# A threshold search in two stages over 16-bit integers in place of one over float32

### What does this kernel compute?

```python
cg = sinkhorn(gf)                                        # shares, all between 0 and 1
vals, idx = jax.lax.top_k(jnp.transpose(cg, (0, 2, 1)), m)   # m = 10000 // 8 = 1250
gate_values = (vals > 0.5).astype(x.dtype)
routed = xf[jnp.arange(h)[:, None, None], idx]
outputs = jnp.einsum('hmei,eio->hmeo', routed, experts)
```

### What does the change do?

The float32 bits of each share are cut into an upper and a lower half of 15 bits, each stored as int16. A first search of 15 rounds finds the upper half of the threshold. Then keys are made: the lower half where the upper half equals the one found, 32767 where it is greater, -1 where it is smaller. A second search of 15 rounds over the keys finds the lower half, and both halves are put together. Trial values are float32 numbers now and change by addition and subtraction. The count reads int16 and writes an int16 tile. GpSimd writes 16 bit values in place of 31.

```diff
--- before.py
+++ after.py
@@ -7,6 +7,7 @@
 F32R = mybir.dt.float32r
 BF16 = mybir.dt.bfloat16
 I32 = mybir.dt.int32
+I16 = mybir.dt.int16
 ALU = mybir.AluOpType
 ACT = mybir.ActivationFunctionType
 AX = mybir.AxisListType.X
@@ -37,6 +38,7 @@
 SINKHORN_ITERS = 8
 GATE_MIN = 1e-10
 FLOAT_BITS = 30
+HALF_BITS = 15
 BAND = P // EXPERTS
 BANDS = (NT + BAND - 1) // BAND
 GROUP = 8
@@ -430,6 +432,10 @@
         same_expert = sbr("same_expert", [P, P])
         same_int = sbr("same_int", [P, P], I32)
         at_least = sbr("at_least", [P, 1])
+        half_hi = work_t[:, 0:BANDS * P // 2].bitcast(I16)
+        half_lo = work_t[:, BANDS * P // 2:BANDS * P].bitcast(I16)
+        found_half = sbr("found_half", [P, 1])
+        found_int = sbr("found_int", [P, 2], I32)
         found_wide = sbr("found_wide", [P, P], I32)
         above = sbr("above", [P, NT, EXPERTS])
         tie = sbr("tie", [P, NT, EXPERTS])
@@ -455,11 +461,11 @@
         col_c = sbr("col_c", [P, EXPERTS])
         col_t = sbr("col_t", [EXPERTS, 1])
         col_diag = sbr("col_diag", [EXPERTS, EXPERTS])
-        bits = sbr("bits", [P, FLOAT_BITS + 1], I32)
+        bits = sbr("bits", [P, HALF_BITS + 1])
         found = sbr("found", [P, EXPERTS])
-        trial = sbr("trial", [P, 1], I32)
-        next_trial = sbr("next_trial", [P, 1], I32)
-        too_high = sbr("too_high", [P, 1], I32)
+        trial = sbr("trial", [P, 1])
+        next_trial = sbr("next_trial", [P, 1])
+        too_high = sbr("too_high", [P, 1])
         zeros_r = sbr("zeros_r", [P, NT])
         zero_rb = sbr("zero_rb", [P, EXPERTS * 3 * BLOCKS], BF16)
         place_hot = sbr("place_hot", [P, 2, GROUP, P], BF16)
@@ -475,6 +481,8 @@
         past_end = sbr("past_end", [P, 1])
 
         x_tok = sbr("x_tok", [P, SLOTS, D])
+        split = x_tok[:, 0:2, :].rearrange("p s d -> p (s d)")[:, 0:BANDS * P].bitcast(I32)
+        seen = x_tok[:, 2, 0:BANDS * P // 2].bitcast(I16)
         y_tok = sbr("y_tok", [P, SLOTS, D])
         tT_hi = sbr("tT_hi", [P, 2, D], F32R)
         tT_lo = sbr("tT_lo", [P, 2, D], F32R)
@@ -924,9 +932,9 @@
             pool.memset(ones_b[:], 1.0)
             pool.memset(zeros_r[:], 0.0)
             pool.memset(zero_rb[:], 0.0)
-            for b in range(FLOAT_BITS):
-                pool.memset(bits[:, b:b + 1], 1 << (FLOAT_BITS - 1 - b))
-            pool.memset(bits[:, FLOAT_BITS:FLOAT_BITS + 1], 0)
+            for b in range(HALF_BITS):
+                pool.memset(bits[:, b:b + 1], float(1 << (HALF_BITS - 1 - b)))
+            pool.memset(bits[:, HALF_BITS:HALF_BITS + 1], 0.0)
             pool.memset(prob_all[:, NT:BANDS * BAND, :], -1.0)
             pool.iota(same_int[:], pattern=[[0, BAND], [1, EXPERTS]], base=EXPERTS * P, channel_multiplier=-1)
             pool.tensor_copy(before_b[:], before[:])
@@ -2140,9 +2148,13 @@
             dve.tensor_scalar(same_int[:], same_int[:], EXPERTS - 1, None, ALU.bitwise_and)
             dve.drain()
             dve.tensor_scalar(same_expert[:], same_int[:], 0.0, None, ALU.is_equal)
-            dve.tensor_copy(trial[:], bits[:, 0:1])
             dve.wait_ge(share_done, SHARES + 1)
-            dve.tensor_copy(prob_t[:], ps[0][:, 0:BANDS * P])
+            dve.tensor_scalar(prob_t[:], ps[0][:, 0:BANDS * P], 0.0, None, ALU.max)
+            dve.drain()
+            dve.tensor_scalar(split, prob_t[:].bitcast(I32), HALF_BITS, None, ALU.logical_shift_right)
+            dve.drain()
+            dve.tensor_copy(half_hi, split)
+            dve.tensor_scalar(prob_t[:].bitcast(I32), prob_t[:].bitcast(I32), (1 << HALF_BITS) - 1, None, ALU.bitwise_and)
             dve.drain()
 
             def low_quarter(n):
@@ -2151,17 +2163,40 @@
                 dve.wait_ge(ew_hi_done, e + 1)
                 dve.tensor_tensor(ew_lo[:, e, k, :], ew_raw[:, e, k, :], ew_hi[:, e, k, :].bitcast(F32), ALU.subtract).then_inc(ew_lo_done, 1)
 
-            for b in range(FLOAT_BITS):
-                dve.tensor_scalar(work_t[:], prob_t[:], trial[:, 0:1].bitcast(F32), 0.0, ALU.is_ge, ALU.add, accum_out=at_least[:])
-                dve.drain().then_inc(share_ready, 1)
-                dve.tensor_tensor(next_trial[:], trial[:], bits[:, b + 1:b + 2], ALU.bitwise_xor)
-                low_quarter(b)
-                dve.wait_ge(share_done, SHARES + 2 + b)
-                dve.scalar_tensor_tensor(too_high[:], ps[3][:, 512:513], float(TOPK), bits[:, b:b + 1], ALU.is_lt, ALU.mult)
-                dve.drain()
-                dve.tensor_tensor(trial[:], next_trial[:], too_high[:], ALU.bitwise_xor)
-                dve.drain()
-            dve.tensor_copy(found_wide[:], trial[:, 0:1].to_broadcast((P, P))).then_inc(share_ready, 1)
+            def search(keys, first):
+
+                dve.tensor_copy(trial[:], bits[:, 0:1])
+                dve.drain()
+                for b in range(HALF_BITS):
+                    dve.tensor_scalar(seen, keys, trial[:, 0:1], 0.0, ALU.is_ge, ALU.add, accum_out=at_least[:])
+                    dve.drain().then_inc(share_ready, 1)
+                    dve.tensor_tensor(next_trial[:], trial[:], bits[:, b + 1:b + 2], ALU.add)
+                    low_quarter(first + b)
+                    dve.wait_ge(share_done, SHARES + 2 + first + b)
+                    dve.scalar_tensor_tensor(too_high[:], ps[3][:, 512:513], float(TOPK), bits[:, b:b + 1], ALU.is_lt, ALU.mult)
+                    dve.drain()
+                    dve.tensor_tensor(trial[:], next_trial[:], too_high[:], ALU.subtract)
+                    dve.drain()
+
+            search(half_hi, 0)
+            dve.tensor_copy(found_half[:], trial[:])
+            dve.tensor_scalar(found_int[:, 0:1], trial[:], 1.0, None, ALU.mult)
+            dve.drain()
+
+            dve.tensor_scalar(split.bitcast(F32), half_hi, found_half[:, 0:1], float(1 << HALF_BITS), ALU.is_gt, ALU.mult)
+            dve.tensor_scalar(prob_t[:], prob_t[:].bitcast(I32), 1.0, None, ALU.add)
+            dve.drain()
+            dve.scalar_tensor_tensor(prob_t[:], half_hi, found_half[:, 0:1], prob_t[:], ALU.is_equal, ALU.mult)
+            dve.drain()
+            dve.scalar_tensor_tensor(half_lo, prob_t[:], -1.0, split.bitcast(F32), ALU.add, ALU.add)
+            dve.drain()
+            search(half_lo, HALF_BITS)
+            dve.tensor_scalar(found_int[:, 0:1], found_int[:, 0:1], HALF_BITS, None, ALU.logical_shift_left)
+            dve.tensor_scalar(found_int[:, 1:2], trial[:], 1.0, None, ALU.mult)
+            dve.drain()
+            dve.tensor_tensor(found_int[:, 0:1], found_int[:, 0:1], found_int[:, 1:2], ALU.bitwise_or)
+            dve.drain()
+            dve.tensor_copy(found_wide[:], found_int[:, 0:1].to_broadcast((P, P))).then_inc(share_ready, 1)
             for n in range(FLOAT_BITS, EXPERTS * KD):
                 low_quarter(n)
             dve.wait_ge(share_done, SHARES + 2 + FLOAT_BITS)
```

### What does the profiler show before the change?

One profiled execution on the slowest core, in us unless ns is written; L12 is line 12 of the kernel. 1 busy time (PEld: TensorE's weight loads), 2 busy tenths in 40 slices (PEclk: granted clock), 3 DMA queues, 4 the chain that ended last, 5 costly groups with the idle time before them and its releaser, 6 DMA issues.

```text
span 3151.5 us, 52415 instructions
## 1 busy us (share of the span) xinstructions
PE 2741.9 (87%) x18191; PEld 2595.5 (82%) x18193; DVE 2241.9 (71%) x5798; ACT 1119.6 (36%) x2044; POOL 1478.6 (47%) x1473
## 2 busy tenths in 40 slices
PE   8999999489999999999999458998999995118998
PEld 8999999389999999999999457888888885117776
DVE  6887785567766666666665458888888885886662
ACT  2222222233333333333332134555555553102332
POOL 6760122674343444444210565666766621006776
PEclk9999999699999999999999678999999997559999
DMA  3343453234344343434442235566655655006887
GB/s 112 122 136 130 136 155 121 79 110 110 106 125 117 111 121 105 121 105 118 115 116 81 70 107 156 177 187 190 189 182 185 187 184 178 0 0 126 140 140 130
DMA packets 219825, 400.30 MB, mean 127 GB/s; under 512 B 95782, under 2 KB 96054, under 8 KB 219552
## 3 DMA queue, kind: packets, MB, share of 16 engines
q1 hardware_dynamic: 139152, 261.57, 26.1%
q0 software_dynamic: 80400, 135.28, 19.6%
HBM read 290.33 MB, written 145.82 MB: 138 GB/s over the span
## 4 chain that ended last, share of the span: by engine, by line
PE 55%; DVE 19%; issue 7%; POOL 7%; DVEq 6%; DMA 3%; ACT 2%; POOLq 1%; ACTq 0%; SPq 0%
PE ps L1275 10%; PE ps L1277 9%; PE ps L1276 9%; PE ps L1238 3%; PE ps L1240 3%; PE ps L1239 3%; PE ps L1302 3%; DVE act_lo L1896 2%; DVE gathered L1884 2%; POOL src_att L844 2%; POOL dst_att L844 2%; POOL out_dram L966 2%; DVE msg_lo L1861 1%; DVEq L1865 1%; PE ps L1316 1%
## 5 line engine op out<-in xcount | busy, mean ns | idle before, releaser
L1275 PE MATMUL ps<-w_hi,act_hi 128*128 128x344 f32 x1896 | 620.3, 327 | 0.0
L1277 PE MATMUL ps<-w_hi,act_lo 128*128 128x344 f32 x1896 | 606.0, 320 | 0.0
L1276 PE MATMUL ps<-w_lo,act_hi 128*128 128x344 f32 x1896 | 605.5, 319 | 0.0
L844 POOL DMA_INDIRECT near_h<-h_rows,src_ok x158 | 162.8, 1030 | 564.9 <-DVEq L1865 525.5
L844 POOL DMA_INDIRECT src_att<-att_rows,src_ok x316 | 308.2, 975 | 166.7 <-issue 95.6
L844 POOL DMA_INDIRECT dst_att<-att_rows,dst_ok x316 | 344.4, 1090 | 88.5 <-issue 88.5
L1289 PE MATMUL ps<-fc_hi,act_hi 128*128 128x256 f32 (+1 forms) x1264 | 368.7, 292 | 0.0
L1290 PE MATMUL ps<-fc_lo,act_hi 128*128 128x256 f32 (+1 forms) x1264 | 368.0, 291 | 0.0
L1291 PE MATMUL ps<-fc_hi,act_lo 128*128 128x256 f32 (+1 forms) x1264 | 366.4, 290 | 0.0
L1055 ACT ACTIVATE act_hi<-ps 128x1024 fp32r<-128x1024 f32 x158 | 161.2, 1021 | 576.6 <-PE ps L1302 569.9
L1275 PEld LDWEIGHTS ps<-w_hi,act_hi 128*128 128x128 f32 x1896 | 357.8, 189 | 1.5
(11 more groups left out here) (392 smaller groups left out, 6201.0 us busy)
## 6 DMA issues: line engine op xcount, KB each, us to landing
own<-h_rows SPq DMA_DIRECT2D x158, 512.0 KB
h_rows<-h_out SPq DMA_DIRECT2D x79, 512.0 KB, 3.0
h_rows<-result SPq DMA_DIRECT2D x79, 512.0 KB
x_in<-in_x_dram SPq DMA_DIRECT2D x78, 256.0 KB
x_plus<-in_x_dram SPq DMA_DIRECT2D x78, 256.0 KB
out_dram<-result SPq DMA_DIRECT2D x40, 256.0 KB, 2.7
xn_rows<-result SPq DMA_DIRECT2D x40, 256.0 KB, 4.1
out_dram<-bias_row SPq DMA_DIRECT2D x38, 256.0 KB, 3.9
```

Of the source, the lines that this page charges most:

```text
L844: pool.indirect_dma_start(out=to, out_offset=None, in_=rows_of, in_offset=bass.IndirectOffsetOnAxis(ap=index, axis=0), bounds_check=end, o ...
L1275: pe.matmul(cols, act_hi[:, g % 2, a], w2_hi[:, k, w], start=(k == 0), stop=False)
L1276: pe.matmul(cols, act_hi[:, g % 2, a], w2_lo[:, k, w], start=False, stop=False)
L1277: mm = pe.matmul(cols, act_lo[:, g % 2, a], w2_hi[:, k, w], start=False, stop=(k == KH - 1))
```

### How fast was the old version?

| What | Before |
|---|---|
| Median of three runs | 3148.76 us (3148.06 to 3152.65) |
| The profiled execution's own time | 3153.27 us |
| Span of the profiled execution | 3151.5 us |
| Busy in the span | PE 87%, DVE 71%, ACT 36%, POOL 47% |
| Search, 2717 to 2785 us of the span: DVE busy | 58.7 of 68 us |
| The same stretch: PE busy, granted clock | 18.4 of 68 us, 0.50 |
| The same stretch: ACT, POOL and DMA | none |

### Did it help?

The kernel needs nearly the same time, 0.23% more.

| What | Before | After |
|---|---|---|
| Median | 3148.76 us | 3155.86 us |
| Runs, lowest to highest | 19, 3144.61 to 3154.3 us | 19, 3150.89 to 3162.3 us |
| Ratio, 95% interval | 1 | 1.0023, 1.0015 to 1.003 |
| Span of the profiled execution | 3151.5 us | 3152.2 us |
| The search, from the start of the shares' copy out of PSUM (where TensorE's results land) to the start of the threshold's | 67.46 us | 73.13 us |

The kernel became slower by 0.23%, 7.1 us by the medians, and the interval says 4.7 to 9.4 us. The two profiled executions differ by 0.7 us only. Single executions of one kernel scatter over more than the whole effect, so the spans can't be compared here, but stretches within them can.

A forecast was written before the change was run, and what follows sets the result against it. VectorE alone was taken to pace the threshold search, its 30 rounds unchanged. Added operations of 5.8 us less 0.5 us on GpSimd gave 5.3 us more, hence 3154 us, range 3142 to 3157 us.

The forecast's parts named there:

- within 0.2%: Whole kernel: the outcome given the highest chance, 0.55, with the time staying within 0.2% of before.
- the range: Whole kernel: 3142 to 3157 us around the predicted 3154 us.
- the mechanism: Threshold search: accumulation keeps the 16-bit count at float32 pace, so rounds stay as they are and added operations cost time.
- this step: Count in the search: float32 gets no faster pace with accumulation, so 16-bit gets none; the opposite would save 10 or 15 us.
- The round was VectorE's alone: Search round of 2.16 us: TensorE's sum is hidden behind ew_lo, so a shorter count shortens every round one for one.
- 1.8 us before round 1: Way into the search: a shift, a copy, a mask, the first trial value and three gaps, overlaps taken off.
- 3.4 us between the halves: Between the two searches: two small copies, two one-source and two two-source operations and a trial value.
- 0.6 us at the end: End of the search: three small operations added on the path.
- The saving on GpSimd: Start of the routing, where VectorE waits for GpSimd: 15 constants fewer, 15/30 of 1.07 us, so 0.5 us less.
- the slower side: Whole kernel: slower by over 0.2%, chance 0.25, since the added operations lie only 1 us short of that bound.

### Why was the prediction right, and which size was off?

The forecast was 5.3 us more (3154 us, 0.17%), most likely within 0.2% of before. Measured were 3155.86 us and 0.23% more, interval 0.15% to 0.30%. The direction, the range and the mechanism held. The outcome judged likeliest, "within 0.2%", was just missed by the measured ratio, and as the interval lies on both sides of 0.2%, the runs don't settle which side it is.

- **The count gains nothing from 16-bit data, because it accumulates. This is the main cause.** It took 879 ns over 640 float32 values before and 879 ns over 640 int16 values after, and a round 2.16 us both times. The forecast had left the 30 rounds as they were, and this step rested on an indirect reading: the accumulating float32 count was slower (879 ns) than a plain float32 operation (482 ns over 632 elements), and what held for float32 was taken to hold for 16 bits. Of that difference 59 ns turned out to be the count's operand, which is a number per partition in place of a constant. A run with ten forms of the comparison showed it outright: with the accumulated output 879 ns for float32, bf16 and int16, without it 553, 386 and 386 ns. Per element that is 1.04 ns with and 0.26 ns without, for int16. The Trainium skill, VectorE: DVE Perf Modes, The perf-mode tier table, gives a plain operation with a scalar four elements a cycle on bf16 data in SBUF and two on float32. The plain forms here agree: int16 took as long as bf16, and float32 167 ns more over 640 elements, another 0.26 ns an element, so float32 took twice int16's time for each. That table doesn't speak of accumulation, and taken for the count it would have promised a gain that the trace denies.
- **The round was VectorE's alone, so a faster count would have paid.** With the accumulated output left out of the changed kernel (its counts and thresholds are then zero; the stretch behind the search stayed as long, 350.8 against 352.2 us) the round fell to 1.65 us, the search by 15.6 us, and the kernel to 3136.45 us, 0.41% under before (0.27% to 0.56%). The int16 rounds would thus have won, had the count been able to use the faster pace, even with the 30 reads of the accumulator (83 ns each, 2.5 us) that went with it.
- **What the change adds is the loss.** Forecast were 1.8 us before round 1, 3.4 us between the halves and 0.6 us at the end. The traces have 2.69 - 0.93 = 1.76 us, 3.66 - 0.25 = 3.41 us and 0.76 - 0.24 = 0.52 us: 5.69 us, and the search as a whole grew by 5.67 us.
- **The added operations alone do it.** Put into the kernel before, where nothing reads their results, they made the search 6.1 us longer (0.3 us of it a pause in one round, of which the kernel before has one fewer), and the kernel 1.0014 times as long (1.0004 to 1.0025). Four times over they made the search 22.5 us longer and the kernel 1.0054 times as long (1.0039 to 1.007).
- **The saving on GpSimd was 0.5 us, as forecast.** The bit values took 1.07 us before and 0.57 us after, and VectorE's wait for GpSimd at the start of the routing fell from 10.99 to 10.44 us. In the kernels with the added operations, which have the old constants, it was 10.71 and 10.94 us.
- **The term that was off: the total.** The traces account for 5.67 - 0.55 = 5.1 us; the medians say 7.1 us. The interval, 4.7 to 9.4 us, holds 5.1, and no further cost was found in the traces. The stretch behind the search varied from 350.8 to 355.7 us between single executions of five kernels, in no order with the search, so the 2 us may be scatter. In the three kernels run several times beside it, the median came out 1.3 to 2.8 us below what search and constants account for, here 2.0 us above, so the residue has both signs. It was not resolved. The forecast lay 1 us under the bound of 0.2%, and the chance of 0.25 for the slower side was small for that distance.

### What carries over to other kernels?

Before data are narrowed for VectorE's sake, look at the form of the instruction that is to gain. If the profile names it CACHE_REDUCE, with an accumulator read (DVE_READ_ACCUMULATOR) behind it, its time here went by the number of elements and not by their type, and narrower data bought nothing. What can be bought is fewer elements, or a form without the accumulated output if something else can add up; the work of preparing the narrow data is then weighed against that. A single-core effect of a few us in 3150 is read from stretches within the traces, and for a small effect on a noisy total the suspected work is best multiplied.

### What did the runs show of the hardware?

- One instruction has a plain and an accumulating form with different paces: over 640 int16 elements 386 and 879 ns, over 320 elements 303 and 546 ns. The accumulating one doesn't change with the type (int16, bf16, float32: 879 ns each over 640 elements). A separate read of the accumulator, 83 ns, follows it.
- A per-partition operand in place of a constant costs 59 ns an instruction in both forms (327 to 386 ns, 820 to 879 ns, int16 over 640 elements). As it is the same at a pace four times slower, it looks like a fixed cost; the constant was not run with another number of elements. The forecast had taken 0.48 us for the comparison with such an operand between the halves; it took 553 ns.
- Even without the accumulation, int16 in and float32 out took float32's time: 553 ns in the changed kernel (a comparison and a multiplication in one instruction), the same as float32 in and out, where int16 in and out took 386 ns.
